# Start of the two attentions and the last step of the preparation, in a decoder layer on one core

**Profile.** The page is one execution under the profiler, slowest core; times in us unless marked ns, Lnnn a source line. Parts: engine busy times, 40 slices in busy tenths (PEclk is TensorE's granted clock), DMA queues, the critical chain, the costliest instruction groups (busy, mean ns, idle before and its releaser), DMA issues. The chain is left out here.

```text
span 3116.7 us, 77411 instructions
## 1 busy us (share of the span) xinstructions
PE 2617.6 (84%) x24119; PEld 1411.1 (45%) x24119; DVE 2262.3 (73%) x4461; ACT 1865.0 (60%) x3767; POOL 1817.6 (58%) x1232
## 2 busy tenths in 40 slices
PE   7999578888886868999999999980999899703999
PEld 3555235555554434555555555540444344301444
DVE  8888667777775767788888888857433467697776
ACT  3444257777775435777777777764233577696333
POOL 3444479999997316999999999986100244300000
PEclk9999779999998988999999999995999999856999
DMA  8999824444445652122122232125544588797332
GB/s 303 337 335 339 271 97 135 132 128 134 128 137 163 242 199 69 53 82 69 52 85 61 56 97 55 44 59 183 206 162 161 194 271 288 252 415 279 112 124 81
DMA packets 324185, 513.52 MB, mean 165 GB/s; under 512 B 36757, under 2 KB 158485, under 8 KB 324074
## 3 DMA queue, kind: packets, MB, share of 16 engines
q1 hardware_dynamic: 320938, 505.88, 48.6%
q0 software_dynamic: 1952, 6.29, 0.6%
q10 hardware_dynamic: 1184, 0.01, 0.0%
HBM read 273.18 MB, written 194.28 MB: 150 GB/s over the span
## 5 line engine op out<-in xcount | busy, mean ns | idle before, releaser
L1164 POOL TENSOR_TENSOR cross_plo<-cross_p 128x2048 f16<-128x2048 f32 (+1 forms) x256 | 850.5, 3352 | 120.2 <-ACT cross_p L979 120.2
L1076 DVE CUSTOM_DVE_ANT_0 cross_junk<-cross_sc,rows 128x1024 bf16<-128x1024 f32 x512 | 622.7, 1223 | 159.2 <-PE cross_sc L865 149.7
L979 ACT ACTIVATE cross_p<-cross_st 128x512 f32<-128x512 f32 x1024 | 556.2, 595 | 205.4 <-PE cross_st L910 205.4
L1164 POOL TENSOR_TENSOR self_plo<-self_p 128x1024 f16<-128x1024 f32 (+7 forms) x512 | 577.3, 1166 | 18.7 <-ACT self_p L979 18.6
L979 ACT ACTIVATE self_p<-self_st,self_strip 128x512 f32<-128x512 f32 (+3 forms) x768 | 415.2, 582 | 148.0 <-PE self_st L908 117.2
L1076 DVE CUSTOM_DVE_ANT_0 self_junk<-self_sc,self_strip 128x1024 bf16<-128x1024 f32 (+7 forms) x512 | 371.1, 752 | 140.3 <-PE self_sc L871 135.3
L905 PE MATMUL cross_st<-cross_qa,cross_ka 97*128 97x512 f16 x1024 | 395.4, 386 | 2.4 <-ACT cross_p L979 1.9
L910 PE MATMUL cross_st<-rows,idbig 128*128 128x512 f16 x1024 | 391.0, 382 | 0.0
L934 PEld LDWEIGHTS cross_o<-cross_vh,cross_p 128*128 128x128 bf16 x4096 | 270.0, 97 | 76.3 <-issue 21.9
L934 PE MATMUL cross_o<-cross_vh,cross_p 128*128 128x65 f16 x4096 | 297.4, 191 | 5.1 <-POOL cross_plo L1164 4.7
L1774 POOL TENSOR_SCALAR v_w<-v_w 128x512 f32<-128x512 f32 x96 | 60.1, 626 | 401.5 <-ACT v_w L1751 401.4
(11 more groups left out here) (256 smaller groups left out, 5843.8 us busy)
## 6 DMA issues: line engine op xcount, KB each, us to landing
self_strip<-self_strips SPq DMA_DIRECT2D x68, 516.0 KB, 3.2
scr_gate<-gt_y SPq DMA_DIRECT2D x96, 256.0 KB, 2.1
v_w<-scr_gate SPq DMA_DIRECT2D x96, 256.0 KB, 4.1
scr_h<-v_w SPq DMA_DIRECT2D x96, 256.0 KB, 4.2
j_h<-scr_h SPq DMA_DIRECT2D x48, 512.0 KB, 9.5
d_o<-scr_o SPq DMA_DIRECT2D x9, 1536.0 KB
scr_up<-v_y SPq DMA_DIRECT2D x48, 256.0 KB, 4.3
j_u<-scr_up SPq DMA_DIRECT2D x24, 512.0 KB, 12.1
```

The lines of the kernel that those rows point to most:

```text
L979: nc.scalar.activation(p32[j][:, b + q0 - a:b + q1 - a], stp[cc % 2][:, 0:q1 - q0], ACT.Exp, bias=bias, scale=SM).then_inc(expd, 1)
L1076: nc.vector.tensor_tensor_reduce(junk[slot % 2][:, 0:w], sc[slot % 2][:, 0:w], bias, 1.0, -3e38, ALU.add, ALU.max, qmax[n % 2][:, qt:qt + ...
L1164: nc.gpsimd.tensor_tensor(plo[j][:, a:z], p32[j][:, a:z], high, ALU.subtract).then_inc(lo_g, 1)
```

**Timings so far.**

| | before |
|---|---|
| time, median of 3 (lowest to highest) | 3118.3 us (3116.58 to 3133.7) |
| profiled execution, its own time | 3118.51 us |
| its span | 3116.7 us |
| PE, DVE, ACT, POOL busy share of the span | 84%, 73%, 60%, 58% |

**Computes.**

```python
scores = einsum('bhqd,bhkd->bhqk', q, k) / sqrt(hd) + bias[None]        # self: slope * distance, or -1e9
x = layernorm(x + softmax(scores) @ v @ Wf + bf)
scores = where(mask == 0, -1e9, einsum(qh, kh) * scale)                 # cross: q = x, k = v = context
x = layernorm(x + softmax(scores) @ vh)
x = layernorm(x + ffn(x))                                              # weights and activations quantised
```

**Change tried.** In the preparation, the last of the four loop steps is written out behind the loop, and it issues no loads of tiles that no later step reads (tokens, context, mask, weights), nor the turns of such tokens.

In both attentions, the loads of the first head begin without a wait for the constant rows of the key operand; the queries' go out on the sync engine, the keys' on ScalarE's queue. The masks of the cross attention's first batch come ahead of the other heads' loads. The first six key score tiles are interleaved with the row score tiles 13 to 18.

In the self attention, the strips of the first four heads are made by ScalarE straight in the four buffers, five more by GpSimd and the other eleven by ScalarE, four before the first exponentials and seven during the first four heads. The small constants are divided anew between VectorE and GpSimd, and each user waits for its own.

```diff
-                with sp.Fori(0, NG // 2) as i:
+                def groups(i, last):
                     for v in range(2):
                         g = i * 2 + v
-                        sp.wait_ge(tr.turned, x_bank(g - 1, KT))
-                        sp.dma_start(xs[v][:], token_group(x, (g + 2) % NG)).then_inc(x_in[v], 16)
+                        if not last:
+                            sp.wait_ge(tr.turned, x_bank(g - 1, KT))
+                            sp.dma_start(xs[v][:], token_group(x, g + 2)).then_inc(x_in[v], 16)
...
-                                sp.dma_start(cs[v][:], token_group(context, (g + 2) % NG)).then_inc(c_in[v], 16)
+                                if not last:
+                                    sp.dma_start(cs[v][:], token_group(context, g + 2)).then_inc(c_in[v], 16)
...
-                                load_mask(t + TG, n)
+                                if not (last and v == 1):
+                                    load_mask(t + TG, n)
...
-                                load_weight((i + (k + NW) // WT) % (NG // 2), (k + NW) % WT)
+                                if not last or k + NW < WT:
+                                    load_weight(i + (k + NW) // WT, (k + NW) % WT)
...
+
+                with sp.Fori(0, NG // 2 - 1) as i:
+                    groups(i, False)
+                groups(NG // 2 - 1, True)
...
+            slopes_made, ramp_made, at_made, kc_made, tri_made, columns_made, place_made, strip_late = (sem(n) for n in (
+                "slopes_made", "ramp_made", "at_made", "kc_made", "tri_made", "columns_made", "place_made", "strip_late"))
+            BY_POOL, BY_ACT = tuple(range(NQK, 9)), tuple(range(9, 13))
+            IN_HEADS = {0: (13, 14), 1: (15, 0), 2: (1, 2), 3: (3,)}
+            LATE_STRIPS = len(BY_ACT) + sum(len(v) for v in IN_HEADS.values())
...
-                sp.wait_ge(ready, NQK)
-                for n in range(NQK):
-                    load_head(0, n)
-                    if n < NQK - 1:
-                        load_values(0, n)
-                    if n == 0 and not causal:
-                        for q in range(UH):
-                            load_mb(0, q)
-                if not causal:
+                load_head(0, 0, keys=False)
+                if causal:
+                    load_head(0, 1)
+                    load_values(0, 0)
+                    sp.wait_ge(place_made, 1)
+                    for n in range(NQK):
+                        sp.dma_start(qa[n][3 * HD + 1:3 * HD + 2, :], place[n:n + 1, :]).then_inc(place_in[n], 16)
+                    sp.dma_start(place_dram, place[:]).then_inc(place_out, 16)
+                else:
+                    for q in range(UH):
+                        load_mb(0, q)
+                    load_head(0, 1)
+                    load_values(0, 0)
                     for q in range(UH):
                         load_nm(0, q)
-                if causal:
-                    sp.wait_ge(ready, NQK + H)
-                    for n in range(NQK):
-                        sp.wait_ge(strip_made, n + 1)
-                        load_strip(0, n)
-                if causal:
-                    sp.wait_ge(placed, 3)
-                    sp.dma_start(place_dram, place[:]).then_inc(place_out, 16)
-                    sp.wait_ge(place_out, 16)
-                    for n in range(NQK):
-                        load_place(0, n)
+                load_head(0, 2)
+                load_values(0, 1)
                 load_max(0, 0)
+                load_head(0, 3)
+                load_values(0, 2)
                 load_max(0, 1)
                 if causal:
-                    sp.wait_ge(strip_made, H)
+                    sp.wait_ge(place_out, 16)
+                    sp.wait_ge(strip_made, len(BY_POOL))
+                    sp.wait_ge(columns_made, 2)
                 NB = H // HB
                 for t in range(HB * UH):
                     step(0, t, False, first=True)
+                if causal:
+                    sp.wait_ge(strip_late, LATE_STRIPS)
...
@@ -937,18 +971,17 @@
                     mm.then_inc(pv_done, 1)
                     return mm
-                if causal:
-                    pe.wait_ge(made, 10 + H)
-                pe.wait_ge(ready, NQK)
-
                 def prologue():
                     for u in range(SLEAD):
                         ahead(0, u, False)
                         if u == UH + 1:
                             turn_max(0, 0, 0)
-                    for u in range(ELEAD):
-                        late_max(0, u, False)
-                        key_scores(0, u)
+                        k = u - (SLEAD - ELEAD)
+                        if k == 0 and causal:
+                            pe.wait_ge(tri_made, 2)
+                        if k >= 0:
+                            late_max(0, k, False)
+                            key_scores(0, k)
...
+                for src, part in ((k_dram[0], 0), (k_dram[1], 1), (k_dram[0], 2)):
+                    act.dma_start(ka[0][part * HD:(part + 1) * HD, :], src.rearrange("b r t -> (b r) t")[0:HD, :]).then_inc(qk_in[0], 16)
+                if not causal:
+                    act.dma_start(kx[0][HD:2 * HD, :], k_dram[0].rearrange("b r t -> (b r) t")[0:HD, GT:S]).then_inc(qk_in[0], 16)
+
+                def make_strip(out, slot):
+
+                    return nc.scalar.activation(out, ramp[slot % 2][:], ACT.Copy, scale=slopes[:, slot:slot + 1])
+
+                if causal:
+                    act.wait_ge(slopes_made, H)
+                    act.wait_ge(ramp_made, 1)
+                    make_strip(strip[0][:, 0:S], 0).then_inc(strip_in[0], 16)
+                    act.wait_ge(at_made, 1)
+                    act.wait_ge(placed, 3)
+                    nc.scalar.activation(place[:], at_q[:], ACT.Copy, scale=slope[0:H, :]).then_inc(place_made, 1)
+                    act.wait_ge(ramp_made, 2)
+                    for n in range(1, NQK):
+                        make_strip(strip[n][:, 0:S], n).then_inc(strip_in[n], 16)
+                    for n in BY_ACT:
+                        make_strip(strips[:, n, 0:S], n).then_inc(strip_late, 1)
...
+                    if causal:
+                        act.wait_ge(columns_made, 2 + NQK)
...
+                    if causal and isinstance(i, int) and i == 0 and t % UH in (3, 6):
+                        for slot in IN_HEADS[t // UH][t % UH // 6:t % UH // 6 + 1]:
+                            make_strip(strips[:, slot, 0:S], slot).then_inc(strip_late, 1)
...
-                for j in range(NQK):
-                    nc.vector.memset(ka[j][3 * HD:KR, :], BIG).then_inc(ready, 1)
                 if causal:
-
-                    dve.wait_ge(made, 10 + H)
                     for n in range(H):
-                        nc.vector.tensor_scalar(strips[:, n, S:SW], kc[:], slopes[:, n:n + 1], SM, ALU.mult, ALU.mult).then_inc(ready, 1)
+                        step_up = 24.0 ** (-(n // 2 + 1) / (H // 2)) / SM
+                        nc.vector.memset(slopes[:, n:n + 1], step_up if n % 2 == 0 else -step_up).then_inc(slopes_made, 1)
+                    dve.wait_ge(slopes_made, H)
                     nc.vector.tensor_tensor(own[:], slopes[:], c["idf"][:, 0:H], ALU.mult).then_inc(placed, 1)
                     dve.wait_ge(placed, 1)
                     nc.vector.tensor_reduce(slope[:], own[:], AX.X, ALU.add).then_inc(placed, 1)
                     dve.wait_ge(placed, 2)
-                    nc.vector.tensor_scalar(place[:], at_q[:], slope[0:H, :], -1.0 / BIG, ALU.mult, ALU.mult).then_inc(placed, 1)
+                    nc.vector.tensor_scalar(slope[:], slope[:], -1.0 / BIG, None, ALU.mult).then_inc(placed, 1)
+                for j in range(2):
+                    nc.vector.memset(ka[j][3 * HD:KR, :], BIG).then_inc(ready, 1)
+
+                def bias_columns():
+
+                    dve.wait_ge(kc_made, 1)
+                    columns = strips[:, :, S:SW]
+                    nc.vector.tensor_tensor(columns, kc[:].unsqueeze(1).to_broadcast([P, H, ST]),
+                                            slopes[:].unsqueeze(2).to_broadcast([P, H, ST]), ALU.mult).then_inc(columns_made, 1)
+                    dve.wait_ge(columns_made, 1)
+                    nc.vector.tensor_scalar(columns, columns, SM, None, ALU.mult).then_inc(columns_made, 1)
+                    dve.wait_ge(columns_made, 2)
+                    for n in range(NQK):
+                        nc.vector.tensor_copy(strip[n][:, S:SW], strips[:, n, S:SW]).then_inc(columns_made, 1)
                 def maxima(i, u):
                     n, at, qt = rows_of(u)
@@ -1115,6 +1186,8 @@
                 def prologue():
                     for u in range(SLEAD):
                         ahead(0, u, False)
+                        if causal and u == 5:
+                            bias_columns()
...
-                    nc.gpsimd.iota(kc[:], pattern=[[P, ST]], base=-S // 2, channel_multiplier=1, allow_small_or_imprecise_dtypes=True).then_inc(made, 1)
```

(75 more changed lines are left out.)

**After the run.** New time over old: 0.9896, so faster.

The changed kernel took 3086.88 us (median of 4, 3085.63 to 3089.86) against 3120.18 us before on the same chip: a ratio of 0.9896, with a 95% interval of 0.9876 to 0.9917, or 33.3 us less. The forecast was 3078 us. The profiled execution took 3089.86 us, the slowest of its four, so the two traces differ by 28.6 us of span, 3116.7 to 3088.1.

A forecast was written before the change was run, and what follows sets the result against it. The prediction took start-up chains at two phase boundaries as what matters, with steady loops behind: preparation -9, self attention -19, cross attention -12, together -40 us, giving 3078 us, range 3058 to 3099.

The forecast's parts named there:

- Preparation: End of the preparation: without loads nobody needs, the last store goes out about 6 us earlier and meets less traffic; -9 us.
- Start of the self attention to the first maximum: Self attention's start: loads issued at once and about three 1024-wide passes, some 6 us, replace 20.7 us behind copied strips; -14 us.
- Interleave of the first key scores with the row scores: Both attentions: key scores begin at the fourteenth of nineteen row scores, so the first low half comes about 6 us sooner in each.
- 1 or 2 were allowed for: Self attention's start: columns and strips on ScalarE and VectorE give back 1 or 2 us of the gain.
- the 4 to 5 that the terms leave: Self attention, first maximum to first low half: about 6 us from earlier key scores, less the 1 or 2 given back.
- Start of the cross attention: Cross attention's start: loads at once and the masks ahead of the other heads' loads; -6 us.
- a steady loop whose length the change leaves alone: The loops behind the starts: their length stays, so time saved before GpSimd's first low-half subtraction reaches the end almost whole.
- the case that it held unlikely: Not faster: loops absorb the lead, the unrolled preparation step and eleven ScalarE strips cost; about 3122 us; same 0.08, slower 0.02.

**Why the prediction was right, and where its sum was off.**

The change brought 33.3 us (ratio 0.9896, 0.9876 to 0.9917), where the forecast was 40, in a range of 3058 to 3099 us that held the time. The main cause is the one that was forecast: work starts sooner at two phase boundaries, and the loops behind keep an engine busy almost without a gap, so that they cannot absorb the lead. In the kernel before that is GpSimd in the self attention (576.1 of 577 us) and TensorE in the cross attention (894.4 of 898 us by the profile, which models the ends of matmuls; GpSimd 847.1). GpSimd's first low half, the first of its subtractions behind the exponentials, starts 27.7 us (self) and 30.9 us (cross) earlier in the span. What differs is the split, and a part that came back.

- Preparation: forecast 9 us, because its last store went out late, behind loads that nobody reads. Right: the store goes out 5.4 us sooner, the next phase begins 11.3 us after it and not 14.0, and so 8.1 us sooner. With the old preparation put back alone, the phase began at 373.4 us again (365.1 in the changed kernel) and the kernel took 3097.5 us, 10.6 more. That run put back the loads and the loop together; what the written-out step does by itself is not shown.
- Start of the self attention to the first maximum: forecast 14 us from copied strips and late loads; measured 16.1 (20.71 to 4.65). The forecast did not say what held the copy. Of this stretch 9.3 us were two gates in a row: sixteen operations of 128x8 on VectorE that ended 13.5 us after the phase's start, and 27 load issues on one queue that ended at 17.3. In the kernel before, with only the order of the queue mended, the first maximum came 18.0 us after the start, and no time was saved (1.0008, 0.9991 to 1.0025); with the sixteen operations merged into two as well it came at 11.4, and the kernel took 0.9977 (0.9960 to 0.9994) of its time. Of these 9.3 us, 7.4 reached the first low half: the second head's strip still came late. The other 6.7 us go with the loads that start at once and the strip that ScalarE writes in place; these two were not taken apart.
- Interleave of the first key scores with the row scores: forecast 6 us in each attention. Right in size for the self attention: without it the first low half came 24.6 us after the first maximum, with it 18.3. But the strips' constant columns on VectorE, moved among the maxima, stop them for 3.4 us, where 1 or 2 were allowed for, so the stretch shrank by 3.5 us and not by the 4 to 5 that the terms leave. In the cross attention the same comparison gives 26.2 against 21.2 to 23.4 us: 2.8 to 5.0 us, less than forecast, because the first key score there waits for the transfer that stores the maxima (0.64 to 3.09 us), however early its own turn comes. The kernel without the interleave took 3095.0 us, 8.1 more.
- Start of the cross attention: forecast 6 us for loads at once and the masks ahead; measured 5.5 (10.83 to 5.36). No run took this part away by itself.
- The step that failed: "a steady loop whose length the change leaves alone". The self attention's loop grew by 7.1 us, from 577.2 to 584.3 between first and last low half, and all of it is GpSimd waiting for exponentials (0.8 to 7.9 us). The forecast had priced the eleven strips on ScalarE as part of the start, and named them as a loss of a few microseconds only in the case that it held unlikely. In the changed kernel seven of them stand between the exponentials of the first four heads, 1.14 us each, and an engine with idle time on average still delays the one operation that the bottleneck waits for next. With these seven made by GpSimd in the idle time before its first low half, the waits fell from 7.9 to 2.9 us and the loop's length to 579.6. The total time of that run, 3087.7 us, does not show the gain; only the trace does. Without the interleave the waits were 1.5 us less, not much more than the 0.9 by which two executions of the same loop differ.

So the sum was 40 and the starts alone gave 38.8 us in the traces; 7.1 us were lost again in one loop and 3.1 in three later stretches. Those last, 0.8 to 1.4 us each, are within what the same code varies by from run to run. A part of the 38.8 is luck of the trace: in two other executions of the same code the cross attention's first low half came about 2 us later after its first maximum.

The Trainium skill, page "DMA: Bandwidth & Descriptors", section "Issuing engines are not separate DMA queues", calls what a second issuing engine saves, the time to initiate DMAs, "usually small relative to the DMA itself". For a single load the trace agrees: an issue took some 0.47 us of the queue, and the first maximum started 3.3 us after the issue of the strip's copy. In a row of issues it adds up: in the kernel before, 27 of them took 12.6 us of the queue ahead of that copy.

```profile
378.00 0.83 SPq L727 DMA_DIRECT2D self_qa<-scr_q_hi  x2
...
390.06 0.42 SPq L727 DMA_DIRECT2D self_ka<-scr_k_hi  x1
390.59 3.33 SPq L748 DMA_DIRECT2D self_strip<-self_strips  x4
```

**What to carry to other kernels.**

At a phase's start, follow back from the first operation of the bottleneck engine and list all that its wait covers: a semaphore that counts sixteen small constants, or a place behind 27 issues in a queue, costs as much as slow work, and behind one gate may stand another, so that mending one alone shows almost nothing. Work that is moved to an engine with spare time belongs in the stretch where the bottleneck waits anyway; between the operations that feed it, even a microsecond is passed on.

**What the runs showed of the hardware.**

Small operations on VectorE waited for the end of GpSimd's. The column operations of the kernel before, and the one behind them, in VectorE's timeline:

```profile
379.63 7.10 DVE L1050 TENSOR_SCALAR self_strips<-self_kc,self_slopes 128x8 f32<-128x8 f32 x16 [1.66 <-POOL self_tri L1154]
386.65 1.02 DVE L1051 TENSOR_TENSOR self_own<-self_slopes,idf 128x16 f32<-128x16 f32 x1
```

That is 0.44 us for 128x8 elements on average, with GpSimd making strips of 1.12 to 1.21 us all the while. Narrow windows of the same trace show VectorE's operations in pairs that keep time with the strips:

```profile
384.30 1.19 DVE L1050 TENSOR_SCALAR self_strips<-self_kc,self_slopes 128x8 f32<-128x8 f32 x2
384.35 1.12 POOL L1169 TENSOR_SCALAR self_strips<-self_ramp,self_slopes 128x1024 f32<-128x1024 f32 x1
...
385.40 1.19 DVE L1050 TENSOR_SCALAR self_strips<-self_kc,self_slopes 128x8 f32<-128x8 f32 x2
385.44 1.12 POOL L1169 TENSOR_SCALAR self_strips<-self_ramp,self_slopes 128x1024 f32<-128x1024 f32 x1
```

Of the sixteen operations, ten took 0.22 to 0.25 us. The other six took 1.02 to 1.03 us: each began 0.11 to 0.22 us after a strip's start and ended 0.02 to 0.03 us after that strip's end. The product of 128x16 began 0.11 us after a strip's start, ended 0.02 us after its end and took 1.02 us; in the changed kernel, where GpSimd's next operation began only behind it, it took 0.17.

Four copies of 128x8 took 2.10 us in the changed kernel, beside GpSimd's last two strips. In the run with the old preparation the last strip ended earlier in their course, and they took 1.22:

```profile
386.44 1.22 DVE L1102 COPY self_strip<-self_strips 128x8 f32<-128x8 f32 x4
```

```profile
381.89 5.53 POOL L1222 TENSOR_SCALAR self_strips<-self_ramp,self_slopes 128x1024 f32<-128x1024 f32 x5
```

There the first copy took 1.00 us and ended 0.03 us after the last strip (387.42); the other three took 0.16 us each. So the sixteen operations that held the first copy of a strip were slow because GpSimd was making strips beside them.

The Trainium skill, page "SBUF — State Buffer", section "Who interferes with whom", says that VectorE and GpSimd share one pair of ports as an exclusive lock. By it a VectorE operation in a 2-port mode, which copies and scalar operations can enter, and one of GpSimd exclude each other: whoever issues first holds the pair for the whole instruction, and the other blocks. An operation with two inputs in SBUF contends with one of GpSimd that reads SBUF. The waits until a strip's end agree with this; that it is the ports that are waited for, no run shows.
